# One condition an engine around the fallback path of a two-layer graph kernel, with the last three output stores behind it

### What is the reference?

```python
edge_index = jnp.stack([src, dst])           # 6,250 nodes of 128 features, 200,000 edges sorted by dst
x = _layernorm(x + _L0_gnn_ref(x, src, dst, edge_attr_128, W, b_W, W_e, b_We), axis=-1)
x = _layernorm(x + _L1_gnn_ref(x, edge_index, W1, b1, gamma, beta), axis=-1)
# layer 0: segment sums of x[src] and of the edge features by dst, over the in-degree, and three products
# layer 1: segment sum of the normalised x[src] @ W1 by dst, then
#   mean = out.mean(axis=0); var = out.var(axis=0)
#   y = (out - mean) * rsqrt(var + 1e-5) * gamma + beta;  y = where(y >= 0, y, 0.01 * y)
return x
```

### What was edited?

The functions of `finish_rows` and `general` no longer open parts of the program by themselves: they return one function an engine. `build` calls for each engine its part of `finish_rows`, then one `If` with its part of `general` and of the repeated `finish_rows`. On SyncE, the stores of chunks 6, 7 and 8 and the waits stand after this `If` with no condition, for both paths; so the store of chunk 6 moves from ahead of the flag's load to behind the `If`, and `LAST_STORES` is 6 and no longer 7. The repeated `finish_rows` ends on SyncE with a wait for its nine chunks to be computed. The bodies of the general path are else the same, two levels less deep in the text, and the two sets of buffers of `finish_rows` become one set.

```diff
@@ -1160,13 +1160,13 @@
                "kept0", "kept1", "kept2", "kept3", "kept_last")
 
 
-def finish_rows(nc, block, out, keep, scratch, U, turn, passed, fast):
+def finish_rows(nc, out, keep, scratch, U, fast):
     ident, y, vec, stats, flag = (keep[k] for k in ("ident", "y", "vec", "stats", "flag"))
     C = max(2 * (z - a) for a, z in CHUNKS)
...
-        LAST_STORES = LC - 1
-        stored = lambda i: len(range(i, LAST_STORES, XB))
...
-        def only_if_asked(engine, name):
-            return engine.If(fast[name] < 1) if turn else nullcontext()
...
+        def form(turn, passed):
...
+            LAST_STORES = LC - 2
+            stored = lambda i: len(range(i, LAST_STORES, XB))
...
                     store(sp, c, U[f"kept{i}"])
                 load_flag(sp, "sp")
                 if turn:
-                    for c in range(LAST_STORES, LC + 1):
-                        store(sp, c, U[f"kept{c % XB}"])
                     for i in range(XB):
-                        sp.wait_ge(U[f"kept{i}"], 16 * (stored(i) + of_buffer(i, XB)))
-
-        def last_stores():
-            @block.sync
-            def _(sp):
-                with sp.If(fast["sp"] > 0):
-                    for c in range(LAST_STORES, LC + 1):
-                        store(sp, c, U["kept_last"])
-                    first_stores_done(sp)
-                    sp.wait_ge(U["kept_last"], 16 * (LC + 1 - LAST_STORES))
-
-        @block.gpsimd
-        def _(pool):
-            with only_if_asked(pool, "pool"):
+                        sp.wait_ge(U[f"kept{i}"], 16 * (turn + 1) * stored(i))
+                    reach_chunk(sp, "xo_ready", LC + 1)
+
+            def last_stores(sp):
+                for c in range(LAST_STORES, LC + 1):
+                    store(sp, c, U["kept_last"])
+                first_stores_done(sp)
+                sp.wait_ge(U["kept_last"], 16 * (LC + 1 - LAST_STORES))
+
...
                         add_x1(c + 2)
                 load_flag(pe, "pe")
 
-        def first_stores_done(sp):
-            for i in range(XB):
-                sp.wait_ge(U[f"kept{i}"], 16 * stored(i))
-
-        return first_stores_done, last_stores
+            def first_stores_done(sp):
+                for i in range(XB):
+                    sp.wait_ge(U[f"kept{i}"], 16 * stored(i))
+
+            parts = {"sp": finish_sp, "pool": finish_pool, "act": finish_act, "dve": finish_dve, "pe": finish_pe}
+            return parts, first_stores_done, last_stores
...
-        @block.sync
-        def _(sp):
-            with sp.If(fast["sp"] < 1):
-                first_stores_done(sp)
-                sp.drain()
-                meet(sp, 1)
...
+        def general_sp(sp):
+            first_stores_done(sp)
+            sp.drain()
+            meet(sp, 1)
...
+        return {"sp": general_sp, "pool": general_pool, "act": general_act, "dve": general_dve, "pe": general_pe}
@@ -1706,10 +1685,37 @@
         block = ctx.enter_context(nc.Block())
         fast = {}
         passed = layers(nc, block, x, src, dst, ea, W0, b0, We, be, keep, scratch)
-        first_stores_done, last_stores = finish_rows(nc, block, out, keep, scratch, U, 0, passed, fast)
-        general(nc, block, fast, first_stores_done, x, src, dst, ea, W0, b0, We, be, keep, scratch)
-        finish_rows(nc, block, out, keep, scratch, U, 1, {}, fast)
-        last_stores()
+        finish_form = finish_rows(nc, out, keep, scratch, U, fast)
+        finish, first_stores_done, last_stores = finish_form(0, passed)
+        general_parts = general(nc, first_stores_done, x, src, dst, ea, W0, b0, We, be, keep, scratch)
+        finish_again, _, _ = finish_form(1, {})
+
+        def end_of(engine, name):
+            finish[name](engine)
+            with engine.If(fast[name] < 1):
+                general_parts[name](engine)
+                finish_again[name](engine)
+
+        @block.gpsimd
+        def _(pool):
+            end_of(pool, "pool")
+
+        @block.vector
+        def _(dve):
+            end_of(dve, "dve")
+
+        @block.tensor
+        def _(pe):
+            end_of(pe, "pe")
+
+        @block.scalar
+        def _(act):
+            end_of(act, "act")
+
+        @block.sync
+        def _(sp):
+            end_of(sp, "sp")
+            last_stores(sp)
 _INS = ["x", "src", "dst", "edge_attr_128", "L0_gnn_W", "L0_gnn_b_W", "L0_gnn_W_e", "L0_gnn_b_We",
```

More of the change, by code:

```diff
@@ L17 @@
 from concourse import mybir
-from contextlib import ExitStack, nullcontext
+from contextlib import ExitStack
 F32 = mybir.dt.float32
@@ L1168, in finish_rows @@
     with ExitStack() as ctx:
-        sb = lambda n, shape, dt: ctx.enter_context(nc.sbuf_tensor(f"u{turn}_{n}", shape, dt))
+        sb = lambda n, shape, dt: ctx.enter_context(nc.sbuf_tensor(f"u_{n}", shape, dt))
         x1_last = sb("x1_last", [P, 2 * F], F32)
@@ L1179, in finish_rows @@
         r = [sb(f"r{i}", [P, C * F], F32) for i in range(RB)]
[L1180 to L1184, removed]
@@ L1185, in finish_rows @@
-        of_buffer = lambda i, n: len(range(i, LC + 1, n))
-        LAST_STORES = LC - 1
-        stored = lambda i: len(range(i, LAST_STORES, XB))
[L1188 to L1195, removed]
@@ L1198, in only_if_asked @@
-        def only_if_asked(engine, name):
-            return engine.If(fast[name] < 1) if turn else nullcontext()
[L1201 to L1207, removed]
-        @block.sync
-        def _(sp):
-            with only_if_asked(sp, "sp"):
+        v_ps = [ctx.enter_context(nc.psum_tensor(f"u_vps{i}", [P, C, F], F32)) for i in range(VB)]
@@ new lines, in form, with store, load_flag, reach_chunk @@
+        def form(turn, passed):
+            rows = lambda a, z, table: table[a * BN:z * BN, :].rearrange("(b p t) f -> p b (t f)", p=P, t=2)
+            tail = lambda table: table[(NB - 1) * BN:N, :].rearrange("(p t) f -> p (t f)", t=2)
+            size = lambda c: 2 * (CHUNKS[c][1] - CHUNKS[c][0])
+            by_block = lambda buf, c: buf[:, 0:F * size(c)].rearrange("p (b q) -> p b q", q=2 * F)
+            of_buffer = lambda i, n: len(range(i, LC + 1, n))
+            LAST_STORES = LC - 2
+            stored = lambda i: len(range(i, LAST_STORES, XB))
+            x1_of = lambda c: x1_last if c == LC else x1[c % XB]
+            def store(sp, c, done):
+                reach_chunk(sp, "xo_ready", c + 1)
+                if c < LC:
+                    sp.dma_start(rows(*CHUNKS[c], out), by_block(xo[c % XB], c)).then_inc(done, 16)
+                else:
+                    sp.dma_start(tail(out), xo[c % XB][0:LAST_P, 0:2 * F]).then_inc(done, 16)
+            def load_flag(engine, name):
+                if turn == 0:
+                    fast[name] = engine.value_load(flag[0:1, 0:1], min_val=0, max_val=1)
+            def reach_chunk(engine, sem, c):
+                if c > 0:
+                    engine.wait_ge(U[sem], c + turn * (LC + 1))
+            def finish_sp(sp):
@@ L1229, in _, with finish_pool @@
                 if turn:
-                    for c in range(LAST_STORES, LC + 1):
-                        store(sp, c, U[f"kept{c % XB}"])
                     for i in range(XB):
-                        sp.wait_ge(U[f"kept{i}"], 16 * (stored(i) + of_buffer(i, XB)))
-        def last_stores():
-            @block.sync
-            def _(sp):
-                with sp.If(fast["sp"] > 0):
-                    for c in range(LAST_STORES, LC + 1):
-                        store(sp, c, U["kept_last"])
-                    first_stores_done(sp)
-                    sp.wait_ge(U["kept_last"], 16 * (LC + 1 - LAST_STORES))
-        @block.gpsimd
-        def _(pool):
-            with only_if_asked(pool, "pool"):
+                        sp.wait_ge(U[f"kept{i}"], 16 * (turn + 1) * stored(i))
[5 more added lines that the diff above has]
+                sp.wait_ge(U["kept_last"], 16 * (LC + 1 - LAST_STORES))
+            def finish_pool(pool):
                 nc.gpsimd.memset(x1_last[:, :], 0.0).then_inc(U["x1_cleared"], 1)
@@ L1252, in _, with finish_act @@
                 load_flag(pool, "pool")
-        @block.scalar
-        def _(act):
-            with only_if_asked(act, "act"):
+            def finish_act(act):
                 act.wait_ge(U["batch_root"], 2 * turn + 1)
@@ L1288, in _, with finish_dve @@
                     row_stds(c)
-        @block.vector
-        def _(dve):
-            with only_if_asked(dve, "dve"):
+            def finish_dve(dve):
                 vv = nc.vector
@@ L1334, in _, with finish_pe @@
                         row_scales(c - 2)
-        @block.tensor
-        def _(pe):
-            with only_if_asked(pe, "pe"):
+            def finish_pe(pe):
                 def add_x1(c):
@@ L1368, in _ @@
                 load_flag(pe, "pe")
-        def first_stores_done(sp):
-            for i in range(XB):
-                sp.wait_ge(U[f"kept{i}"], 16 * stored(i))
-        return first_stores_done, last_stores
+            def first_stores_done(sp):
[3 more added lines that the diff above has]
```

(250 more changed lines are left out.)

### Where does the old version spend its time?

One profiled execution on the slowest core, in us unless ns is written; L12 is line 12 of the kernel. 1 busy time (PEld: TensorE's weight loads), 2 busy tenths in 40 slices (PEclk: granted clock), 3 DMA queues, 4 the chain that ended last, 5 costly groups with the idle time before them and its releaser, 6 DMA issues.

```text
span 946.0 us, 31072 instructions
## 1 busy us (share of the span) xinstructions
PE 895.1 (95%) x12296; PEld 800.0 (85%) x12296; DVE 686.1 (73%) x1587; ACT 465.0 (49%) x991; POOL 406.1 (43%) x495
## 2 busy tenths in 40 slices
PE   5688999999999999999999999999999999999994
PEld 4577888888988988999999999999988988888863
DVE  5898999999999988899888889888822111112254
ACT  3775666666666665566565556566532000000045
POOL 3546755767766654355434445434330110111100
PEclk9899999999999999999999999999999999999997
DMA  5657989888888887777777677779463987788544
GB/s 163 215 210 233 378 296 375 303 311 312 301 287 314 289 310 243 257 246 237 249 265 279 220 256 236 223 266 312 160 262 120 401 321 272 263 294 322 203 146 135
DMA packets 95686, 247.94 MB, mean 262 GB/s; under 512 B 41128, under 2 KB 63356, under 8 KB 89644
## 3 DMA queue, kind: packets, MB, share of 16 engines
q1 hardware_dynamic: 92268, 240.58, 72.4%
q0 software_dynamic: 2400, 4.88, 1.5%
q10 hardware_dynamic: 864, 0.39, 0.2%
HBM read 185.46 MB, written 60.35 MB: 260 GB/s over the span
## 4 chain that ended last, share of the span: by engine, by line
PE 85%; DVE 7%; ACT 3%; DMA 2%; issue 2%; POOL 1%; ACTq 0%; DVEq 0%; POOLq 0%
PE x_ps L809 26%; PE pair_ps L873 19%; PE pair_ps L791 14%; PE e_ps L828 10%; PE x_ps L817 9%; PE j_ps L855 2%; DVE lo_oh L561 2%; DVE key_oh L564 2%; DMA rows<-in_dst,row_i 1%; PE pair_ps L882 1%; PE j_ps L856 1%; ACT counts L993 1%; PE u_vps L1357 1%; DMA xsplit<-in_dst 1%; ACT u_xo L1273 1%
## 5 line engine op out<-in xcount | busy, mean ns | idle before, releaser
L993 ACT CAST counts<-pair_ps 128x800 bf16<-128x800 f32 x391 | 319.5, 830 | 252.0 <-PE pair_ps L791 234.8
L809 PE MATMUL x_ps<-counts,xsplit 128*128 128x256 bf16 (+1 forms) x2500 | 310.9, 270 | 0.0
L561 DVE TENSOR_TENSOR lo_oh<-counter,lo_t 128x1024 bf16<-128x1024 bf16 x391 | 273.3, 699 | 49.9 <-PE pair_ps L791 47.9
L809 PEld LDWEIGHTS x_ps<-counts,xsplit 128*128 128x128 f16 x2500 | 225.7, 97 | 29.8 <-issue 7.9
L564 DVE TENSOR_TENSOR key_oh<-counter,key_t 128x800 bf16<-128x800 bf16 x391 | 233.0, 596 | 0.0
L791 PE MATMUL pair_ps<-key_oh,lo_oh 128*128 128x100 bf16 x3128 | 205.3, 208 | 13.4 <-DVE key_oh L564 6.1
L791 PEld LDWEIGHTS pair_ps<-key_oh,lo_oh 128*128 128x128 bf16 x3128 | 180.2, 97 | 28.6 <-DVE key_oh L564 10.7
L828 PE MATMUL e_ps<-streams 128*32 128x128 f32 x3528 | 108.5, 277 | 0.5 <-issue 0.5
L817 PE MATMUL x_ps<-counts,zown 128*128 128x256 bf16 (+1 forms) x840 | 103.2, 269 | 0.0
L873 PE MATMUL pair_ps<-streams,zown 128*128 128x256 bf16 x904 | 101.8, 273 | 0.0
L828 PEld LDWEIGHTS e_ps<-streams 128*32 128x32 f32 x3528 | 95.0, 111 | 5.4 <-issue 1.5
(11 more groups left out here) (174 smaller groups left out, 881.7 us busy)
## 6 DMA issues: line engine op xcount, KB each, us to landing
streams<-in_edge_attr SPq DMA_DIRECT2D x196, 576.0 KB
counts_kept<-counts SPq DMA_DIRECT2D x10, 1664.0 KB, 8.7
streams<-counts_kept SPq DMA_DIRECT2D x6, 1664.0 KB, 7.0
counts<-counts_kept SPq DMA_DIRECT2D x4, 1664.0 KB, 7.6
counts_kept<-counts SPq DMA_DIRECT2D x2, 3200.0 KB, 13.0
streams<-counts_kept SPq DMA_DIRECT2D x2, 3200.0 KB, 14.6
dinv_row<-dinv_rows SPq DMA_DIRECT2D x25, 128.0 KB, 5.3
edst<-in_dst SPq DMA_DIRECT2D x196, 4.5 KB
```

What stands on the lines that cost most here:

```text
L561: dv.tensor_tensor(lo_oh[:, at % RING, :, :, :], counter[:, :, :].unsqueeze(1).to_broadcast([P, SW // 2, P, 2]), pairs(lo_t[b % 2][:, w]). ...
L809: last = nc.tensor.matmul(x_ps[:, 0, 0:n], xsplit[:, q // 2, q % 2, :], by_hi[:, q // 2, :], start=(q == 0), stop=(q == 2 * HI - 1))
L993: a.copy(out.rearrange("p h (g n) -> p h g n", g=2), pair_ps[at % 2][:, :, 0:4 * KW].rearrange("p g (n h) -> p h g n", h=HI)).then_inc(S[" ...
```

### How fast was the old version?

| | us |
|---|---|
| median of 3 runs (lowest, highest) | 948.84 (948.3, 949.46) |
| the profiled execution, its own time | 947.83 |
| its span in the profile | 946.0 |
| TensorE matmuls busy in the span | 895.1 (95%) |
| VectorE busy | 686.1 (73%) |
| ScalarE busy | 465.0 (49%) |
| GpSimd busy | 406.1 (43%) |
| queue 1 (transfers of data), share of 16 DMA engines' span | 72.4% |

### What did the forecast say?

TensorE was taken to bound the first 908 us and SyncE to set the end; 4.3 us saved less 0.6 given back is 3.7 of 948.84, about 945.1 us, range 943.7 to 947.5.

### Faster or slower?

The edit hardly moved the run time (-0.32%).

The changed kernel took 944.6 us, the median of 20 runs (941.8 to 949.03); the kernel before took 947.54 us in 20 runs beside them (943.97 to 954.97). The ratio is 0.9968, with a 95% interval from 0.9954 to 0.9982: faster by 0.3%, some 3.0 us. The span of the profiled execution went from 946.0 to 943.3 us, its own time from 947.83 to 945.08.

A forecast was written before the change was run, and what follows sets the result against it.

The forecast's parts named there:

- The predicted path: TensorE bounds the first 908 us, unchanged; in the last 14 us SyncE sets the end, storing the finished last chunk late.
- Two of three conditions costly, the third cheap: On SyncE before the change: of three conditions within 5.8 us, two are jumps taken and the third is cheap.
- One jump with the flag's load at 3 us: On SyncE after the store of chunk 5: flag's load plus one jump cost about 3 us, reaching the stores at 935.5.
- The earlier issue: SyncE's last store, of chunk 8, goes out at 936.55 and not 940.83: 4.3 us saved.
- Crowding at 0.6 us: At the last store: 0.6 us given back, as 640 KB of two stores are in flight ahead of it.
- nearly all of the 5.8 us is a step that stays: Rival on SyncE: one step such as fetching behind a far jump stays; last store at 939.1, kernel 947.7 us.
- one longer jump costs more than the three conditions: Rival on SyncE: one longer jump costs, say, 9 us; last store at 942.3, kernel 950.3; slower by over 0.2%: 0.03.

### Why was the prediction right in its direction and where its sizes were off?

**The main cause.** SyncE's own program stood between the last finished chunk and its store: 5.83 us from the store of chunk 6 to that of chunk 7, for a flag's load and three conditions, two of them jumps taken. With one condition and the store of chunk 6 left ahead of it, that way was 3.68 us and the finish ended 1.94 us earlier; with the store moved behind the single condition as well, the end came another 0.77 us earlier. Each of these is read from one profiled execution. Together that is the 2.71 us by which the finish became shorter (36.40 to 33.69 us from the start of VectorE's batch-norm aggregate, which opens the finish, to the end), and it fits the ratio of 0.9968 over 20 runs. With two conditions on SyncE alone, 2.08 us of it were gone again (35.77); with two on the other four engines, nothing was (33.45).

**The predicted path, right.** I said that TensorE's 908 us stay as they are and that SyncE sets the end, with the last chunk ready 4.3 us ahead of its store. The batch-norm aggregate starts at 909.60 and 909.61 us, and the gap shrank to 0.6 us.

**Two of three conditions costly, the third cheap: right.** I took two of the three conditions for jumps that cost, and the third for cheap. In the kernel before, SyncE's rows show 2.6 us from the first condition to the second, 2.3 from the second to the third, and 0.1 from the third, which isn't taken, to the store. With two conditions on SyncE in the changed kernel, the second far jump cost 2.16 us. The Trainium skill's page "Advanced Engine Details and Errata", section on control flow timing, gives about 108 ns for a compare-and-branch; the untaken condition at 0.1 us and a near taken one at 0.20 us bear that out roughly, while a far one cost twenty times as much.

**One jump with the flag's load at 3 us: this step failed.** It measured 3.80 us: 0.8 to the end of the flag's load and to the condition, and 3.0 from the condition to the store. My 3 us are about half of the 5.8, as if those were two equal jumps and nothing else. The flag's load stays whole, and the jump that stays was dearer than either of the two before (2.6 and 2.3 us). It took 2.6 and 2.8 us in the two kernels that store chunk 6 ahead of it and 3.0 in the five in which it starts 2.1 us earlier, with one condition, two or three; why isn't shown. That made the stores late: the first was issued at 936.28 and not 935.5, and chunk 8, finished at 936.64, waited until 937.24 behind the two stores ahead of it. The earlier issue was worth 3.59 us, not 4.3. That the chunk was finished 0.13 us later than before (936.64 in place of 936.51) cost nothing here, since SyncE was busy with the two stores ahead until 937.19.

**Crowding at 0.6 us: right in direction, too small.** From the issue of the last store to the end it took 5.17 us before and 6.06 after, 0.89 us more: its issue took 0.61 us in place of 0.36, and the wait behind it 4.8 in place of 4.3. With the three stores spread out, in the run without a condition on SyncE, that wait was 3.8 us. A forecast from the first of the three stores would have been steadier: in all five kernels that issue them in a row, the end came 6.8 to 7.0 us behind it.

**The time, nearer than its terms.** The two sizes together make 2.7 us where 3.7 were forecast. That 944.6 us lie only 0.5 from the forecast 945.1 is in part luck: I counted from 948.84, the median of three runs, and the kernel before took 947.54 in 20 runs beside the changed one. From there, a gain of 3.7 would have made 943.8.

**The rivals.** That nearly all of the 5.8 us is a step that stays was half true: 3.8 of it stays, and 3.0 of that is the one far jump. That one longer jump costs more than the three conditions fell: the single jump goes over the general path and the repeated finish at once and leaves 3.80 us, where two jumps over the same two parts took 5.96. Its 950.3 us left out the 0.6 of crowding that the other sums have; with it they would be 950.9.

**Why a far jump costs 2 to 3 us.** A jump over four waits cost 0.20 us and one over the repeated finish 2.16 us, and only the second brought one more packet on instruction queue 14. So the distance sets the price. The Trainium skill's page "Runtime: NRT & Kernel Launch", section "Instruction fetch mechanics", says that a taken branch to a target outside the window already fetched has to wait for a fetch. These runs agree, with 2.0 us as the difference, but none of them varied the fetch by itself.

### What carries over to other kernels?

Code that never runs still costs its jump: on the engine that issues the last transfers, put all skipped code behind one condition, and count far jumps, not conditions. Let the jump begin before the last results are due, but keep the stores that it delays few: with the three last stores in a row the wait behind them was up to 4.8 us, and 3.8 with the stores spread out. On engines that are done earlier, and that nobody waits for, the same conditions cost nothing that these runs can show.

### What did the runs show of the hardware that I had not expected?

A far jump on SyncE took 2.6 to 3.0 us as the first one and 2.1 to 2.3 as the second, a near one 0.2, and a condition that isn't taken 0.1. The packets of instruction queue 14 went with SyncE's far jumps, 50, 52 and 53. Those of queue 8 went with the other engines: 101 in the three kernels in which these have two conditions each, and 100 in the five in which they have one.

ScalarE's flag load is on the way to chunk 8, and it was longer in some kernels. This is the first piece of it in the chain of the kernel after, and then in the one with a single condition and the store of chunk 6 ahead of it:

```profile
934.31 0.34 ACTq L1201
```

```profile
935.43 0.23 ACTq L1201
```

It took 0.34 to 0.38 us in the changed kernel, with three conditions and the store moved, with conditions doubled on SyncE or on the others, and with the short second jump, and 0.22 or 0.23 in the kernel before, with the store put back, and with no condition on SyncE. The long ones are those in which SyncE is on its way over a far jump at that moment. Whether its fetch is what slows the load wasn't tried; it is the 0.13 us by which chunk 8 came later, which did not delay the end of the changed kernel.

The issue of the store of chunk 7 took 0.38 and 0.39 us in the two kernels that store chunk 6 well ahead of it. In the six where the store of chunk 6 had gone out 0.4 to 1.1 us ahead, it took 0.48 to 1.06 us. What holds up an issue there is left open.
